# Cross-attention and FFN: the first layer norm's z made by ScalarE from a scale and a shift

**Trace summary.** How to read it: one execution, slowest core, us unless ns; L and a number is a source line. 1 busy time by engine, 2 the same in 40 slices (tenths; PEclk the granted TensorE clock), 3 DMA queues, 4 the chain that set the end, 5 groups by cost and what they waited for, 6 DMA issues and landing times.

```text
span 591.1 us, 12005 instructions
## 1 busy us (share of the span) xinstructions
PE 558.3 (94%) x4807; PEld 465.6 (79%) x4807; DVE 487.5 (82%) x702; ACT 305.8 (52%) x505; POOL 365.7 (62%) x282
## 2 busy tenths in 40 slices
PE   6986998999999999999987997999999999999996
PEld 6675887888889888898875776888888888888884
DVE  3499987898889988898679995797979797978675
ACT  1435344444454444544464634675757575757562
POOL 1558676757677677767667544666666666565561
PEclk9999999999999999999999997999999999999999
DMA  8523064132312322222320413012121212101012
GB/s 269 175 57 109 21 198 129 68 108 90 109 55 72 108 92 72 74 89 72 127 73 21 156 57 142 2 55 89 53 90 55 89 54 89 55 18 54 18 54 89
DMA packets 27764, 50.36 MB, mean 85 GB/s; under 512 B 2955, under 2 KB 4669, under 8 KB 27581
## 3 DMA queue, kind: packets, MB, share of 16 engines
q1 hardware_dynamic: 27229, 48.80, 24.3%
q10 hardware_dynamic: 480, 0.80, 0.5%
HBM read 32.49 MB, written 16.78 MB: 83 GB/s over the span
## 4 chain that ended last, share of the span: by engine, by line
PE 78%; DVE 6%; DMA 5%; POOL 4%; issue 3%; ACT 2%; SPq 2%; POOLq 0%; DVEq 0%; ACTq 0%
PE bank L924 46%; PE ps_s L924 15%; PE bank L998 5%; PE bank L1014 4%; PE ps_s L972 4%; DMA ss<-in_L_xattn_Wv 2%; PE bank L1039 2%; PE bank L946 2%; POOL ss L380 2%; POOL ss L388 1%; DMA fw<-y_between 1%; DVE ssum L721 1%; DMA xs<-in_x 1%; POOL wqo_r L371 1%; DVE z L653 1%
## 5 line engine op out<-in xcount | busy, mean ns | idle before, releaser
L452 POOL TENSOR_TENSOR hs_r<-ss,hs_r 128x512 fp32r<-128x512 f32 x63 | 90.4, 1434 | 92.8 <-ACT hs_r L622 92.2
L601 ACT ACTIVATE ss<-ps_s,bias_c 128x512 f32<-128x512 f32 x128 | 88.0, 689 | 69.1 <-PE ps_s L924 65.9
L924 PE MATMUL ps_s<-p1t_r,v_r 128*128 128x512 f32 x384 | 113.5, 405 | 0.3 <-DVE p1t_r L772 0.3
L924 PE MATMUL bank<-hs_r,u_r 128*128 128x512 f32 x384 | 110.4, 397 | 0.7 <-DVE hs_r L783 0.7
L380 POOL TENSOR_TENSOR ss<-ss,smax 128x1232 f32<-128x1232 f32 x32 | 75.0, 2343 | 53.5 <-DVE smax L716 53.5
L924 PE MATMUL bank<-zt_r,wqo_r 128*128 128x256 f32 x768 | 99.2, 285 | 2.3 <-DVE zt_r L661 2.3
L924 PE MATMUL bank<-wqo_r,ot_r 128*128 128x512 f32 x384 | 97.7, 403 | 0.7 <-DVE ot_r L729 0.5
L924 PEld LDWEIGHTS bank<-zt_r,wqo_r 128*128 128x128 f32 x768 | 92.5, 188 | 4.8 <-DVE zt_r L661 2.6
L924 PEld LDWEIGHTS bank<-hs_r,u_r 128*128 128x128 f32 x384 | 72.9, 190 | 18.2 <-DVE hs_r L783 1.1
L388 POOL TENSOR_TENSOR ss<-ss,rsum 128x1024 f32<-128x1024 f32 x32 | 61.5, 1922 | 39.9 <-DVE rsum L723 39.7
L924 PEld LDWEIGHTS bank<-wqo_r,ot_r 128*128 128x128 f32 x384 | 69.9, 188 | 16.4 <-DVE ot_r L729 0.9
(11 more groups left out here) (89 smaller groups left out, 826.6 us busy)
## 6 DMA issues: line engine op xcount, KB each, us to landing
xs<-in_x SPq DMA_DIRECT2D x64, 256.0 KB, 3.3
y_between<-xs SPq DMA_DIRECT2D x32, 256.0 KB, 2.0
xs<-y_between SPq DMA_DIRECT2D x4, 1024.0 KB, 5.9
fw<-y_between SPq DMA_DIRECT2D x4, 1024.0 KB, 5.5
out<-xs SPq DMA_DIRECT2D x16, 256.0 KB, 2.0
out<-fw SPq DMA_DIRECT2D x16, 256.0 KB, 2.0
ss<-in_L_xattn_Wq SPq DMA_DIRECT2D x2, 512.0 KB, 10.4
xs<-in_L_xattn_Wo SPq DMA_DIRECT2D x1, 1024.0 KB, 11.2
```

The lines of the kernel that those rows point to most:

```text
L452: pool.tensor_tensor(hs[:, c % 4, 1, :], hg[:, c % 4, :], hs[:, c % 4, 0, :].bitcast(F32), ALU.subtract)\
L601: act.activation(hg[:, c % 4, :], ps_s[:, c % 4, :], ACT.Gelu_apprx_tanh, bias=b1_c[:, c:c + 1]).then_inc(h_gelu, 1)
L924: mm = pe.matmul(ps, lhs(a), rhs(c), start=first and i == 0, stop=last and i == len(PASSES) - 1)
```

**Timings so far.**

| | before |
|---|---|
| median of 3 runs | 595.11 us (592.86 to 596.4) |
| profiled execution | 592.9 us |
| its span | 591.1 us |
| PE busy | 558.3 us (94%) |
| DVE busy | 487.5 us (82%) |
| POOL busy | 365.7 us (62%) |
| ACT busy | 305.8 us (52%) |
| chain that ended last, by engine | PE 78%, DVE 6%, DMA 5%, POOL 4%, issue 3%, ACT 2%, SPq 2% |

**Task.**

```python
# x: (2, 2048, 512), context: (2, 77, 384), 16 heads of 32, all float32
def _layernorm(x, axis=-1, eps=1e-05):
    m = jnp.mean(x, axis=axis, keepdims=True)
    v = jnp.var(x, axis=axis, keepdims=True)
    return (x - m) / jnp.sqrt(v + eps)

# cross-attention: q from z = layernorm(x), k and v from the context
q = (query @ Wq + bq);  k = key_value @ Wk + bk;  v = key_value @ Wv + bv
attn = softmax(clip(einsum('bhqd,bhkd->bhqk', q, k) * scale, -CLAMP, CLAMP))
att = einsum('bhqk,bhkd->bqhd', attn, v).reshape(B, Nq, Cq) @ Wo + bo
# low-rank FFN
ffn = lambda x: gelu((x @ U1) @ V1 + b1) @ U2 @ V2 + b2

x = x + att(layernorm(x))
x = x + ffn(layernorm(x))
```

**Modification.** z of the first layer norm is made by ACT, as Identity(x * rstd + shift), in place of DVE's (x - mean) * rstd. POOL makes the shift, -mean * rstd, with two operations on 128 x 1 elements for each block, behind rstd; a new semaphore, `shift_done`, tells ACT. DVE keeps the statistics. In ACT's list the z of block n + 2 stands in block n, behind the first two copied parts of tile 0's probabilities and ahead of the third; the z of blocks 0 and 1 stand in the opening, and that of block 2 behind the first exponential.

```diff
+        z_shift = sb("z_shift", [P, 4])
@@ POOL, rstd_of
                 pool.tensor_tensor(rstd[:, 2 * b:2 * b + 2], var_e[:, 2 * b:2 * b + 2], mhalf[:, 0:2],
                                    ALU.pow).then_inc(rstd_done, 1)
+                pool.wait_ge(rstd_done, n + 1)
+                for k in (2 * b, 2 * b + 1):
+                    last = pool.tensor_scalar(z_shift[:, k:k + 1], mv[:, k, 0:1], rstd[:, k:k + 1], -1.0,
+                                              ALU.mult, ALU.mult)
+                last.then_inc(shift_done, 1)
@@ ACT
+            def norm_z(j, b):
+                n = 2 * j + b
+                act.wait_ge(shift_done, n + 1)
+                for u in range(2):
+                    k = 2 * b + u
+                    until(act, zt_full, 2 * n + u - 1)
+                    act.activation(z[:, u, :], xa[:, k, :], ACT.Identity, bias=z_shift[:, k:k + 1],
+                                   scale=rstd[:, k:k + 1]).then_inc(z_done, 1)
...
+            norm_z(0, 0)
             for half in range(2):
                 act.wait_ge(in_wq[half], 16)
...
             q_copy(0, 0, 0)
+            norm_z(0, 1)
             act.wait_ge(in_wo, 16)
             act.activation(wo_r[:, 0, :, :], wo_f, ACT.Copy).then_inc(wo_hi, 1)
...
                         if before:
                             copy_probs(*shift(j, b, -1), u, (0, 1))
+                        if u == 0 and there(NA, j, b, 2) and not is_block(0, j, b):
+                            norm_z(j + 1, b)
...
                         if u == 0 and there(NA, j, b, 0):
                             exponent(j, b, 0)
+                        if u == 0 and is_block(0, j, b):
+                            norm_z(1, 0)
@@ DVE
-            def norm_z(j, b):
-                n = 2 * j + b
-                dve.wait_ge(rstd_done, n + 1)
-                for u in range(2):
-                    k = 2 * b + u
-                    until(dve, zt_full, 2 * n + u - 1)
-                    dve.tensor_scalar(z[:, u, :], xa[:, k, :], mv[:, k, 0:1], rstd[:, k:k + 1],
-                                      ALU.subtract, ALU.mult).then_inc(z_done, 1)
...
-            norm_z(0, 0)
...
-            norm_z(0, 1)
...
                 clip(0, 0, 1)
-                norm_z(1, 0)
...
                 clip(0, 1, 1)
-                norm_z(1, 1)
...
-                        if u == 0 and there(NA, j, b, 2):
-                            norm_z(j + 1, b)
```

More of the change, by code:

```diff
@@ L182, in xattn_ffn @@
             sem(n) for n in ("wq_hi", "wq_lo", "wq_lo_pool", "wo_hi", "wo_lo", "bias_ready"))
-        stats_done, mv_done, var_done, rstd_done, z_done = (
-            sem(n) for n in ("stats_done", "mv_done", "var_done", "rstd_done", "z_done"))
+        stats_done, mv_done, var_done, rstd_done, shift_done, z_done = (
+            sem(n) for n in ("stats_done", "mv_done", "var_done", "rstd_done", "shift_done", "z_done"))
         zt_full, zt_hi, zt_lo, q_full, q_done = (
```

**Outcome.** Slower: a run takes 0.59% more time than it did.

| | before | after |
|---|---|---|
| median of 20 runs | 592.88 us | 596.08 us |
| ratio to before | | 1.0059, 95% interval 1.0040 to 1.0077 |
| span of the profiled execution | 591.1 us | 594.5 us |
| DVE busy | 487.5 us | 449.4 us |
| ACT busy | 305.8 us | 328.8 us |

The kernel became slower by 0.6% (the medians lie 3.2 us apart), although DVE lost 38 us of work. The median lies inside the forecast range. The ratio is a little beyond the half per cent that was called no change, with an interval that reaches to both sides of it.

What follows compares the result with a forecast made beforehand. The prediction took TensorE to bound the attention behind the opening. It added 3.0 us for the late third part, less 1.9 and 0.5 us in the opening, about +0.5 us, for 595.5 us, range 592.0 to 599.5.

Steps and rivals of the forecast that it cites:

- No measurable difference: Whole kernel: the sum of about +0.5 us leaves the time within 0.5%, chance 0.65.
- slower by over 0.5%: Whole kernel: the time grows by more than 0.5%, chance 0.20.
- Steady blocks: Blocks 4 to 15: neither the gain on VectorE nor the load on ScalarE reaches TensorE, 0 us.
- The late third part: Block 1: ScalarE stands at block 3's z, the third part is copied near 52.4 us, TensorE turns the next tile 3.0 us later.
- What comes back: Opening: TensorE's wait of 1.92 us for VectorE's low part of z is removed, 1.9 us gained.
- The opening half a microsecond earlier: Opening: earlier sums bring it forward by another half us.
- The clock: Before 52 us: TensorE's idle stretch grows from 1.62 to over 4 us, its granted clock falls, next projections run at half speed.
- its way to a slower kernel: The strongest rival: TensorE's clock falls behind the longer idle stretch before 52 us, about 599 us; slower had chance 0.20.
- its sum of 3.0 - 1.9 - 0.5: Late third part in block 1, less TensorE's removed wait and the earlier opening: about +0.5 us.

**Why the prediction came out half right.**

**The main cause.** The changed kernel is slower because ACT, in block 1, is made to stand at the z of block 3 until POOL has made its rstd and shift, while the third copied part of the probabilities, which TensorE needs, is behind that z in ACT's list. TensorE waits 5.08 us there, 1.62 us before. With that one z moved behind the copy, and all else of the change kept, the kernel took 0.9974 of the time before (0.9959 to 0.9989), where the changed kernel took 1.0059 and, on the same chip, 1.0045. In both, TensorE ran the projection behind the wait at low clock (4.92 us, and 4.56 to 5.02), so the wait itself, 3.45 us longer in the changed kernel, is what parts them in block 1. With only the copy held back in the kernel before, and no z moved, it took 1.0066 (1.0041 to 1.0090).

**The number, 595.5 us against 596.08: in part luck.** The forecast added half a microsecond to a median of 3 runs, 595.11 us. Over 20 runs the kernel before takes 592.88 us, so the change cost 3.2 us and not 0.5. "No measurable difference" had a chance of 0.65 and did not come; "slower by over 0.5%", with 0.20, came narrowly (1.0059, 1.0040 to 1.0077).

**Steady blocks, forecast at 0 us: right.** From 110 to 290 us TensorE is busy for 180.00 of 180 us in both profiles and a block takes 18.68 us in both, though DVE's busy time there fell from 160.50 to 135.65 us. DVE at 89% was the busiest engine beside TensorE, and still what it was spared is worth nothing: it was ahead of TensorE. The 14 us more on ACT fell in its waits.

**The late third part, forecast at 3.0 us: right in kind, a little small.** The forecast had ACT stand at the z of block 3 and copy the third part behind it. TensorE's turning of the next tile's probabilities comes 6.21 us after the scores, before 2.75, which is 3.46 us more. The two z took ACT 1.52 us and not the 1.2 that its copies from PSUM suggested; the shift took 0.50 us, as estimated.

**What comes back, forecast at 1.9 us from TensorE's wait for the low part of z: wrong.** That wait shrank only from 1.92 to 1.42 us, and the time from the turning of z to the weighting of v behind it from 2.99 to 2.46. The forecast took the wait to hang on DVE's late z alone, since DVE was the engine named behind it. With z off DVE, the low part waits for ACT's high part instead (DVE stood idle 5.02 us for it), and that one for TensorE's turning of z. This chain leaves TensorE 1.41 to 1.42 us of waiting in each of the four other runs too, also in the one where z stayed on DVE, so only 0.5 us of the 1.92 were DVE's delay. The row named the last engine in the chain, and taking work from that engine uncovered the next one. That the waits behind the late turn together gave back about 2.0 us all the same is luck: besides this 0.5 us, 1.15 us came from the step of the projection, which held a wait of 0.95 us for a copied part before (4.05 us, and 2.90 at full clock without it), and 0.36 us from the gap ahead of the turning of z.

**The opening half a microsecond earlier: right.** From the first scores to the fourth TensorE took 17.87 us before and 17.32 us after, 0.55 us less. With no z ahead of it in DVE's list, the first sum of the exponentials starts 0.57 us sooner behind the first scores, and TensorE's wait for the low part of the next z shrinks from 1.98 to 0.68 us (before, then after):

```profile
28.74 1.13 PE L972 MATMUL ps_s<-kt,qt 32*128 32x77 f32 x32
...
37.20 1.43 DVE L721 TENSOR_REDUCE ssum<-ss 128x16 f32<-128x1232 f32 x1
...
41.45 3.12 PE L924 MATMUL bank<-zt_r,wqo_r 128*128 128x256 f32 x24 [1.98 <-DVE zt_r L661]
```

```profile
29.45 1.13 PE L978 MATMUL ps_s<-kt,qt 32*128 32x77 f32 x32
...
37.34 1.44 DVE L731 TENSOR_REDUCE ssum<-ss 128x16 f32<-128x1232 f32 x1 [0.68 <-ACT ss L532]
...
41.71 3.09 PE L930 MATMUL bank<-zt_r,wqo_r 128*128 128x256 f32 x24 [0.68 <-DVE zt_r L673]
```

In this profile the gain is hidden, since the first scores themselves come 0.71 us later, behind a projection of k that took 5.04 us in place of 3.38. In a second profile of the changed kernel that projection took 3.38 us and the fourth scores came 0.58 us earlier than before. The slow projection of k shows in three of the four profiles with z on ACT and in neither of the two with z on DVE; whether the change brings it about is not shown.

**The clock, put at nothing in the sum: the step that failed most.** The forecast named as its way to a slower kernel, near 599 us, that TensorE's clock falls behind the longer wait, and left the cost out of its sum of 3.0 - 1.9 - 0.5. The clock did fall, and the kernel took 596.08 us. The turning and the projection behind the wait took 1.94 and 5.02 us in place of 1.09 and 3.09. Counted from start to start, and against a projection of 2.90 us at full clock, that is 2.7 us more in block 1; but the kernel before had its own stretch of low clock there, a weighting of v of 3.36 us, which the changed one ran in 1.96. So the clock costs 1.3 us net in block 1, and the waits 1.4 (3.46 - 2.04), which together are the 2.71 us that block 1 grew by.

With 32 transposes whose results nothing reads, which kept TensorE at work in the same wait, the granted clock stayed at 1.00 and the two took 1.07 and 3.06 us. The Trainium skill, in "TensorE: Matmul & The Clock Gate", Part 1, says that the default state is throttled and that activity releases the throttle; the run with the transposes agrees, with 1.00 against 0.55 granted from 50 to 60 us. The kernel then took 1.0014 of the time before (0.9990 to 1.0037), by medians 1.8 us less than the changed kernel on the same chip (1.0025 to 1.0066), with intervals that overlap. Block 1 takes 14.49 us there, no longer than before (14.51), but only since the kernel before pays 1.40 us for its own low clock in it. The waits alone, 1.4 us in block 1 less 0.55 in the opening, come to about +0.9 us, near the forecast sum; the clock is what the sum lacked.

**What stays open.** A short wait doesn't keep the clock up either. The kernel before ran its weighting of v in block 1 at a low clock (3.36 us in place of 1.96, behind a wait of 1.92 us), and with the z moved back the projection took 4.92 us behind a wait of 1.63 us. Why that wait of 1.63 us was followed by a low clock there, and the 1.62 us at the same place in the kernel before was not, is not shown by one profile of each; the waits ahead of it were even shorter with the z moved back (0.68 and 0.73 us, against 1.98 and 0.79). So the share of the loss that goes to the clock is known only from the run that held it, and there with a wide margin. Some 1 us of the 3.2 lies outside the stretches followed here and is not accounted for.

**What to carry to other kernels.**

When work moves to another engine, look first at what stands behind it in that engine's list: an engine at 52% busy still blocks everything behind the first instruction whose input isn't there yet, and the opening of a pipeline, where inputs come just in time, needs an order of its own. Work taken off an engine that runs ahead of the bounding one, however busy it is, is worth nothing; here the whole change was worth 0.26% (0.11 to 0.41) with one operation put in the right place, and minus 0.6% without. Where the bounding engine is TensorE, a wait can cost more than its own length, through slower work behind it; here the work behind a wait of 5.08 us took 2.7 us longer. A rival that names such a fall belongs in the sum, with its chance, and not beside it.

**What the runs showed of the hardware.**

An operation on 128 x 512 elements read from SBUF with a scale and a bias for each partition takes ACT 0.83 us, a copy of the same size from PSUM 0.60 us, and two of the former in a row end 1.52 us after the first began. The Trainium skill, in "VectorE: DVE Perf Modes", section "The TRN2 errata", gives ScalarE a fixed cost of 224 cycles from SBUF and 172 from PSUM; an estimate by that page at 1.2 GHz is 0.61 and 0.57 us. The order agrees, the size for the z does not, and the measurement decides. The z also reads a scale and a bias for each partition, which the copy does not, and no run here parts that from where the elements come from.

One z operation on DVE took from 0.53 to 2.48 us, with a short and a long one side by side in most blocks. All z of the kernel before, by tile (shortest, median and longest in ns), and all z of the changed kernel:

```profile
L653 DVE TENSOR_SCALAR z<-xs,mv,rstd x32: 528/548/2479, 8.7 to 275.4; 128x512 f32<-128x512 f32 x32
```

```profile
L484 ACT ACTIVATE z<-xs,z_shift,rstd x32: 800/828/832, 9.8 to 281.5; 128x512 f32<-128x512 f32 x32
```

The long ones stand beside POOL's subtraction of the maxima, which itself took up to 2.48 us next to them, and 2.25 us in all but one of 32 after the change. The Trainium skill, in "SBUF — State Buffer", section "SBUF: two separate sides", tells of a pair of ports that DVE, in a two-port mode or with two inputs from SBUF, and POOL lock against each other for a whole instruction. The longest z is as long as POOL's operation, which agrees; that this z takes the pair is not shown otherwise. On ACT every z lies within 0.80 to 0.83 us.
